# Attention scores of two heads on the two 64-row halves of the array, in plain fp32

### Which function is being tuned?

```python
qkv = inputs @ W_qkv
q, k, v = jnp.split(qkv, 3, axis=-1)          # each reshaped to (b, l, 16, 64)
score = jnp.einsum('bihd,bjhd->bijh', q, k) / D ** 0.5
masked_score = score * mask + 1e+30 * (mask - 1.0)     # causal
wmat = jax.nn.softmax(masked_score, axis=2)
out = jnp.einsum('bijh,bjhd->bihd', wmat, v).reshape(b, l, H * D)
return out @ W_out
```

### Which lines change?

The low halves of q and k and the zero-padded q go; q and k are copied once, by ScalarE, as fp32. A pair's scores are six plain fp32 matmuls: for each tile of rows one for the first head on array rows 0 to 63 and one for the second on rows 64 to 127, the two in separate banks (sA and tA for the first head, sB and tB for the second as wide and narrow banks). Both heads of a pair are masked one after the other. The transposes of a head go into the banks that the scores of its pair position have just left, so they wait for the masking, and the next scores wait for the copies of the transposes. UNITS has three places a pair in place of four. The output weights move behind probsT in memory.

```diff
-            def scores(h, b):
-                p = h // 2
-                pe.wait_ge(q_lo_taken, nth(b, NP, p))
-                pe.wait_ge(k_lo_taken, nth(b, NP, p))
-                if not (isinstance(b, int) and b == 0 and h == 0):
-                    pe.wait_ge(masked, b * (NT * H) + NT * h)
-                for t in (0, 2, 1):
-                    bk, o = score_bank[t]
-                    n = (FEW, 2 * TP, LP)[t]
-                    q = slice(t * TP, (t + 1) * TP)
-                    last = mm3(bk[0:TP, o:o + n], qz_hi[:, p % 2, h % 2, q], qz_lo[:, p % 2, h % 2, q],
-                               kk_hi[:, p % 2, 0:n], kk_lo[:, p % 2, 0:n], True, True)
-                last.then_inc(scores_done, 1)
+        wide, narrow = (sA, sB), (tA, tB)
+        def score_at(i, t):
+            return (narrow[i], 0) if t == 1 else (wide[i], 0 if t == 2 else L)
+        SCORE_TILES = (2, 0, 1)
...
+            def scores(p, b):
+                pe.wait_ge(q_taken, nth(b, NP, p))
+                pe.wait_ge(k_taken, nth(b, NP, p))
+                if not (isinstance(b, int) and b == 0 and p == 0):
+                    pe.wait_ge(masked, (b * NP + p) * (2 * NT))
+                if not (isinstance(b, int) and b == 0 and p < 2):
+                    pe.wait_ge(probsT_act, (b * NP + p) * 2 - 2)
+                    pe.wait_ge(probsT_dve, (b * NP + p) * 2 - 2)
+                for t in SCORE_TILES:
+                    n = (t + 1) * TP
+                    for i in range(2):
+                        bk, o = score_at(i, t)
+                        half = slice(i * HD, (i + 1) * HD)
+                        last = mm(bk[0:TP, o:o + n], qq[half, p % 2, t * TP:(t + 1) * TP], kk[half, p % 2, 0:n],
+                                  True, True)
+                    if t < 2:
+                        last.then_inc(scores_done, 1)
...
 # TensorE, transposes
                 pe.wait_ge(probs_ready, nth(b, H, h))
+                if after is not None:
+                    pe.wait_ge(masked, after)
...
 # ScalarE, take
                 if kind == "q":
-                    copy(qz_hi[0:HD, index % 2, 0, :], src[0:HD, 0:LP])
-                    copy(qz_hi[HD:, index % 2, 1, :], src[HD:, 0:LP]).then_inc(q_hi_taken, 1)
+                    copy(qq[:, index % 2, :], src[:, 0:LP]).then_inc(q_taken, 1)
                 elif kind == "k":
-                    copy(kk_hi[:, index % 2, :], src[:, 0:LP]).then_inc(k_hi_taken, 1)
+                    copy(kk[:, index % 2, :], src[:, 0:LP]).then_inc(k_taken, 1)
...
 # VectorE, take
-                if kind == "q":
-                    ve.wait_ge(q_hi_taken, count_of(kind, index, bb))
-                    for a, half in enumerate((slice(0, HD), slice(HD, 2 * HD))):
-                        last = V.tensor_tensor(qz_lo[half, index % 2, a, :], src[half, 0:LP],
-                                               qz_hi[half, index % 2, a, :].bitcast(F32), ALU.subtract)
-                    last.then_inc(q_lo_taken, 1)
-                elif kind == "k":
-                    ve.wait_ge(k_hi_taken, count_of(kind, index, bb))
-                    V.tensor_tensor(kk_lo[:, index % 2, :], src[:, 0:LP], kk_hi[:, index % 2, :].bitcast(F32),
-                                    ALU.subtract).then_inc(k_lo_taken, 1)
...
 # VectorE, one step of the list
                     if 0 in rels:
                         mask_max(2 * p, b)
+                        mask_max(2 * p + 1, b)
...
-                    if prel in rels:
-                        probs_T(2 * pp, pb)
                     for un in units_of(places[0], rels):
                         take(un, b)
                     if prel in rels:
-                        divide(2 * pp + 1, pb)
-                    for un in units_of(places[1], rels):
-                        take(un, b)
+                        probs_T(2 * pp, pb)
                     if 0 in rels:
-                        mask_max(2 * p + 1, b)
+                        divide(2 * p, b)
...
                     if prel in rels:
                         probs_T(2 * pp + 1, pb)
                     if 0 in rels:
-                        divide(2 * p, b)
+                        divide(2 * p + 1, b)
```

More of the change, by code:

```diff
@@ L59 @@
 UNITS = [
-    [[("q", 1, 0)], [], [("k", 1, 0), ("q", 2, 0), ("v", (0, 2), 0)], [("k", 2, 0)]],
-    [[("wout", 0, -1)], [], [("wout", 1, -1)], [("wout", 2, -1)]],
-    [[], [("q", 3, 0), ("conv", 0, 1)], [("k", 3, 0)], [("conv", 1, 1), ("conv", 2, 1)]],
[5 rows of a table removed]
+    [[("q", 1, 0)], [("k", 1, 0), ("q", 2, 0), ("v", (0, 2), 0)], [("k", 2, 0)]],
+    [[("wout", 0, -1)], [("wout", 1, -1)], [("wout", 2, -1)]],
+    [[("q", 3, 0), ("conv", 0, 1)], [("k", 3, 0)], [("conv", 1, 1), ("conv", 2, 1)]],
[5 rows of a table added]
 ]
@@ L130, in tower @@
         nT_lo = sb("nT_lo", [128, 2, LP], F32R)
[L132 to L135, removed]
+        qq = sb("qq", [128, 2, LP])
+        kk = sb("kk", [128, 2, LP])
         vv = sb("vv", [TP, 2, NT, D])
         probs = sb("probs", [TP, 4, 2 * L])
+        probsT = sb("probsT", [TP, 2, 2 * L])
         attention_end = cursor[0]
-        probsT = sb("probsT", [TP, 2, 2 * L])
+        wo_hi = sb("wo_hi", [128, NP, D], F32R)
+        wo_lo = sb("wo_lo", [128, NP, D], F32R)
+        wout_end = cursor[0]
         n2T_start = cursor[0]
         n2T = sb("n2T", [128, 2, L])
-        wo_hi = sb("wo_hi", [128, NP, D], F32R)
-        wo_lo = sb("wo_lo", [128, NP, D], F32R)
         h1 = sb("h1", [TP, 2 * NT * D])
@@ L185, in tower @@
         attn_start = cursor[0]
-        assert x_end - phase_start >= BLOCK * 4 and attention_end - phase_start >= 2 * BLOCK * 4
+        assert x_end - phase_start >= BLOCK * 4
+        assert attention_end - phase_start >= (BLOCK + WCOLS) * 4 and wout_end - phase_start >= 2 * BLOCK * 4
         aT_hi = sb("aT_hi", [128, NP, L], F32R)
@@ L229, in tower @@
         score_cols = {0: (0, TP), 2: (TP, 3 * TP), 1: (4 * TP, 2 * TP)}
-        FEW = 130
-        score_bank = {0: (sA, 0), 2: (sA, FEW), 1: (sB, 0)}
+        wide, narrow = (sA, sB), (tA, tB)
+        def score_at(i, t):
+            return (narrow[i], 0) if t == 1 else (wide[i], 0 if t == 2 else L)
+        SCORE_TILES = (2, 0, 1)
         xT_landed, x_landed = sem("xT_landed"), sem("x_landed")
@@ L242, in tower @@
         pe_done = {k: sem(f"pe_{k}") for k in PER_BATCH}
-        q_hi_taken, q_lo_taken = sem("q_hi_taken"), sem("q_lo_taken")
-        k_hi_taken, k_lo_taken, v_taken = sem("k_hi_taken"), sem("k_lo_taken"), sem("v_taken")
+        q_taken, k_taken, v_taken = sem("q_taken"), sem("k_taken"), sem("v_taken")
         nT_hi_taken, nT_lo_taken = sem("nT_hi_taken"), sem("nT_lo_taken")
@@ L279, in tower @@
         taken = {
-            "q": [q_lo_taken], "k": [k_lo_taken], "v": [v_taken], "wout": [wout_taken],
+            "q": [q_taken], "k": [k_taken], "v": [v_taken], "wout": [wout_taken],
             "nT2": [nT2_taken], "conv": [conv_taken], "nT": [nT_lo_taken],
@@ L639, in probs_T @@
                 ac.wait_ge(probsT_done, nth(b, H, h))
-                copy(probsT[:, h % 2, 0:L], tA[0:TP, 0:L]).then_inc(probsT_act, 1)
+                copy(probsT[:, h % 2, 0:L], wide[h % 2][0:TP, 0:L]).then_inc(probsT_act, 1)
             def split(b, k, rels):
@@ L657, in emit @@
                         copy(aT_hi[:, vp, :], pv[:, 0:L]).then_inc(aT_hi_made, 1)
+                    if 0 in rels:
+                        exps(2 * p, b)
                     for un in units_of(places[0], rels):
                         take(un, b)
-                    if 0 in rels:
-                        exps(2 * p, b)
                     if prel in rels:
                         probs_T(2 * pp, pb)
+                    if 0 in rels:
+                        exps(2 * p + 1, b)
                     for un in units_of(places[1], rels):
@@ L667, in emit @@
                         split(b, 2 * p, rels)
-                    for un in units_of(places[2], rels):
-                        take(un, b)
-                    if 0 in rels:
-                        exps(2 * p + 1, b)
                     if prel in rels:
                         probs_T(2 * pp + 1, pb)
-                    for un in units_of(places[3], rels):
+                    for un in units_of(places[2], rels):
                         take(un, b)
@@ L740, in _ @@
             V.memset(ones[:, :], 1.0)
-            for qz in (qz_hi, qz_lo):
-                V.memset(qz[HD:, :, 0, :].bitcast(F32), 0.0)
-                V.memset(qz[0:HD, :, 1, :].bitcast(F32), 0.0)
             V.memset(nT_hi[:, :, L:LP].bitcast(F32), 0.0)
@@ L772, in take @@
                 src = bank_of(unit)
-                if kind in ("v", "nT2"):
+                if kind in ("q", "k", "v", "nT2"):
                     return
@@ L776, in take @@
                 ve.wait_ge(pe_done[kind], count_of(kind, index, bb))
-                if kind == "q":
-                    ve.wait_ge(q_hi_taken, count_of(kind, index, bb))
```

(51 more changed lines are left out.)

### What did one profiled run look like?

How to read it: one execution, slowest core, us unless ns; L and a number is a source line. 1 busy time by engine, 2 the same in 40 slices (tenths; PEclk the granted TensorE clock), 3 DMA queues, 4 the chain that set the end, 5 groups by cost and what they waited for, 6 DMA issues and landing times.

```text
span 1124.6 us, 24696 instructions
## 1 busy us (share of the span) xinstructions
PE 1013.4 (90%) x6862; PEld 895.9 (80%) x6863; DVE 832.9 (74%) x2524; ACT 551.6 (49%) x1557; POOL 275.2 (24%) x227
## 2 busy tenths in 40 slices
PE   3399999989989989999998999997199999999996
PEld 2388898888889878888888889886178888888886
DVE  4779878878878987887887897874356666666664
ACT  2167556756665764765665576672022222222221
POOL 1524324143232332413314322211101111111111
PEclk7599999999999999999999999997599999999999
DMA  8145433434423523433343342446784757774110
GB/s 261 59 141 166 154 130 125 140 112 139 168 84 112 190 79 122 137 126 127 131 150 111 114 140 85 141 150 254 242 340 144 284 193 298 303 303 187 37 32 11
DMA packets 77909, 174.90 MB, mean 156 GB/s; under 512 B 11662, under 2 KB 34322, under 8 KB 74768
## 3 DMA queue, kind: packets, MB, share of 16 engines
q1 hardware_dynamic: 61488, 154.81, 39.1%
q0 software_dynamic: 7424, 11.15, 3.3%
q10 hardware_dynamic: 8928, 8.19, 2.5%
HBM read 110.54 MB, written 64.55 MB: 156 GB/s over the span
## 4 chain that ended last, share of the span: by engine, by line
PE 65%; DVE 17%; issue 7%; ACT 5%; DMA 3%; SPq 1%; POOL 0%; DVEq 0%; ACTq 0%; POOLq 0%
PE aux L1121 35%; PE sA L1121 10%; PE sB L1121 6%; PE pv L1261 6%; DVE probs L872 3%; DVE probs L883 3%; DVE qz_lo L780 3%; PE tA L1248 2%; ACT probs L634 2%; PE tB L1248 2%; DVE n L830 2%; DMA xs<-token_rows 1%; ACT qz_hi L598 1%; DMA bias<-in_conv_b 1%; PE tA L1335 1%
## 5 line engine op out<-in xcount | busy, mean ns | idle before, releaser
L634 ACT ACTIVATE probs<-probs,nmax 125x125 f32<-125x125 f32 (+2 forms) x384 | 189.0, 495 | 66.8 <-DVE nmax L872 66.2
L534 POOL TENSOR_TENSOR raw<-raw,raw_hi 128x512 fp32r<-128x512 f32 x96 | 125.6, 1308 | 223.3 <-ACT raw_hi L598 223.3
L883 DVE TENSOR_SCALAR probs<-probs,rinv 125x125 f32<-125x125 f32 (+2 forms) x384 | 153.5, 456 | 4.5
L692 ACT ACTIVATE sg<-gs 128x512 f32<-128x512 f32 x62 | 39.2, 632 | 199.0 <-DVE gs L1078 199.0
L872 DVE CUSTOM_DVE_ANT_0 probs<-sA,mask 125x125 f32<-125x125 f32 (+1 forms) x256 | 105.8, 413 | 24.8 <-issue 17.3
L1121 PE MATMUL aux<-nT_hi,wq_hi 128*128 128x376 f32 x256 | 93.6, 366 | 9.1 <-ACT n2T L598 4.7
L585 POOL DMA_INDIRECT out_rows<-yo,ids x31 | 30.2, 974 | 289.9 <-DVE yo L1096 289.9
L1261 PE MATMUL pv<-probsT,vv 125*64 125x375 f32 (+2 forms) x768 | 98.7, 392 | 1.9 <-ACT probsT L598 1.6
L1121 PE MATMUL sA<-kk_hi,qz_hi 128*125 128x130 f32 (+1 forms) x256 | 85.7, 335 | 14.7 <-DVE nmax L872 9.3
L1121 PE MATMUL aux<-ew,actT_hi 128*128 x496 | 95.7, 291 | 0.5 <-DVE ys L1090 0.5
L598 ACT ACTIVATE aT_hi<-pv 128x375 fp32r<-128x375 f32 x64 | 31.0, 484 | 132.1 <-PE pv L1261 132.1
(11 more groups left out here) (201 smaller groups left out, 2864.6 us busy)
## 6 DMA issues: line engine op xcount, KB each, us to landing
raw<-in_w SPq DMA_DIRECT2D x96, 256.0 KB, 3.3
expert_w_hi<-raw_hi SPq DMA_DIRECT2D x96, 256.0 KB, 2.0
expert_w_lo<-raw SPq DMA_DIRECT2D x96, 256.0 KB, 2.4
ew<-expert_w_hi SPq DMA_DIRECT2D x8, 3072.0 KB, 10.6
ew<-expert_w_lo SPq DMA_DIRECT2D x8, 3072.0 KB, 10.3
ew<-in_b SPq DMA_DIRECT2D x8, 1024.0 KB, 4.7
xT_in<-in_xT SPq DMA_DIRECT2D x8, 750.0 KB, 4.8
x_in<-in_x SPq DMA_DIRECT2D x8, 750.0 KB
```

What stands on the lines that cost most here:

```text
L534: pool.tensor_tensor(raw[:, i, :].bitcast(F32R), raw[:, i, :], raw_hi[:, i, :].bitcast(F32), ALU.subtract).then_inc(chunk_lo_made, 1)
L634: last = nc.scalar.activation(s, s, ACT.Exp, bias=nmax[:, h % 4, t:t + 1], scale=-1.0, accum_out=rsum[:, h % 4, t:t + 1])
L692: nc.scalar.activation(sg[:, j, :], gs[:, j, :], ACT.Sigmoid).then_inc(gated, 1)
L883: last = V.tensor_scalar(s, s, rinv[:, h % 4, t:t + 1], None, ALU.mult)
```

### What were the times without the change?

| what | before |
|---|---|
| time, median of 3 runs | 1121.77 us |
| span of the profiled execution | 1124.6 us |
| TensorE busy in the span | 1013.4 us (90%) |
| VectorE busy | 832.9 us (74%) |
| ScalarE busy | 551.6 us (49%) |
| GpSimd busy | 275.2 us (24%) |
| chain that ended last, by engine | PE 65%, DVE 17%, issue 7%, ACT 5%, DMA 3% |

### Did it help?

New time over old: 0.9386, so faster.

The changed kernel takes 1052.82 us, the median of four runs (1048.84 to 1053.5), against 1120.68 us for the kernel before in the same session. The ratio is 0.9386, with a 95% interval of 0.936 to 0.9413: 68 us less.

The account below looks back on a forecast made before the run. The prediction took TensorE to lead the attention, with VectorE close behind. From 1122 us it took 67 for paired scores and 15 for lighter VectorE and ScalarE work net of a tighter ring: 1040 us, range 1000 to 1095.

Parts of the forecast that it names:

- row halves run side by side as column halves do: In a pair's scores: two heads on array row halves overlap like the values' column halves, saving about 1.05 us a step.
- the strongest way to the other side: In a pair's scores: row halves do not overlap, costing 0.35 us more a pair; with the tighter ring, 1144 us.
- TensorE's 67 us: In the attention's 64 pair steps: paired scores save 1.05 us of TensorE each, all on the leading engine, 67 us.
- relief and ring would net 10 to 20 us: In the attention steps: less VectorE and ScalarE work, against a tighter ring, leaves 10 to 20 us more gain; 15 taken.
- tighter ring of waits: In the attention: transposes wait for the same step's masks, next scores for the transposes' copies; a cost without its own size.

### Why was the forecast right, and what in its sum was not?

**The time and the direction held.** The forecast was 1040 us, within 1000 to 1095; the kernel took 1052.8 us against 1120.7 before. The main cause is that the change takes work off TensorE and, in the same step, off VectorE and ScalarE, which set the pace in turn. The load taken off VectorE and ScalarE (three subtractions and one copy a pair, with their waits; the relief, for short) is worth 38 us by itself: with it alone in the old kernel the time was 1081.65 us. The other 29 us came with TensorE's shorter scores, net of what the new order (a pair at a time, in banks that scores and transposes share) costs; in the old order (a head at a time, in banks of their own), scores cut to about 1.7 us a pair gave 28. How the gain is split depends on what is taken first, and neither half does it alone. With the scores paired but the old load put back the kernel took 1165.2 us, 45 us more than before. With the relief but both heads on the same 64 rows it took 1133.8 us.

**That row halves run side by side as column halves do, held.** It was read from the values, whose pair on two column halves took 1.43 us. The scores of a pair take 1.47 us on two row halves, from about 2.5 us. On one half they took 2.74 us, and the whole kernel was 81 us longer, as 64 x 1.27 us make it. This was also the strongest way to the other side in the forecast, 1144 us if the halves did not overlap: a sound price, for a condition that did not hold.

**That all of TensorE's 67 us would come off the end, failed.** The step of the sum was "64 x 1.05 = 67 us, all of it on the leading engine". TensorE was busy for 95% of a window, but busy is not leading: of the chain of waits that ended last it held 65% before, and VectorE 17%. Even with the relief in place, where TensorE held 84%, 54 us less of its work (two fp32r products a score in place of three, in the old order) gave 28 us, 1081.65 to 1053.4 us: about half. The rest ran into waits for VectorE and ScalarE, whose shares of the chain rose from 6 to 8 and from 1 to 5%. In the one step of the changed kernel that was followed, the exponentials and copies on ScalarE fill the time from the masks to the next scores.

**That relief and ring would net 10 to 20 us, was too coarse, and that the two errors nearly cancelled is luck.** The forecast added 15 us for the relief less what the new order's tighter ring of waits costs; TensorE's term came out some 38 us too large, this one some 23 too small. The relief is worth 38 us in the old order and 112 us in the new one. In the new order the next scores wait for the copies of the transposes, and these stand on VectorE behind six masks and a division, so a longer list on VectorE reaches TensorE. With the three subtractions back on VectorE, and no other engine waiting for them, 132 us more of its busy time made the changed kernel 141 us longer, and the scores waited 83 us for VectorE's copies in place of 0.9. Not all of that is VectorE's own time. The granted clock of TensorE was 0.91 between 160 and 255 us in place of 1.00, and the same matmuls kept it busy for 985.7 us in place of 937.9; the forecast had no term for a clock that falls when TensorE waits.

What the ring itself costs at the load that is left is small: the old order with scores of about 1.7 us a pair took 1053.4 us, the new one with 1.47 us 1052.8 us. If the 0.23 us a pair counted at the half rate above, that is some 7 us (an estimate), of which 5 lie in the first batch (74.4 against 69.5 us). With scores of 2.7 to 2.9 us a pair it was 12 to 23 us, most of it in a first batch at a lower clock.

**Left open.** The relief was not divided between VectorE's subtractions, ScalarE's copy and the waits for them in the old order, the lower clock was not separated from the load that brings it, and pairing could not be tried in the old order, whose banks hold one head's scores at a time. The new place of the output weights in memory was not tried alone.

### What carries over to other kernels?

When two engines are each as busy as here (95% and 81 to 83% of a window), don't credit a saving on the fuller one in full: ask in which steps it rules, and price the relief of the other as a term of its own. A trade that shortens the matmuls and tightens a ring through another engine needs that engine's list to get shorter in the same change: with the old load in the new ring the kernel was 112 us slower than without it, part of it because TensorE's clock fell as it waited. Matmuls with 64 rows of contraction were worth pairing on the two row halves, with outputs in separate banks (the only form tried): 2.74 us of scores became 1.47 us. Unpaired, plain fp32 lost to three fp32r products, 1122.15 against 1081.65 us. And check a cost read as the distance between two starts against the engine's busy time: here it said 24 us where 40 came.

### What did the runs show of the hardware?

VectorE's work on SBUF operands can take several times as long when GpSimd works on tensors at the same time. In the changed kernel three divisions that took 0.87 us ten microseconds before took 3.01 us while GpSimd added the halves of the input (timeline; start, length, engine, line, operation):

```profile
451.75 0.87 DVE L872 TENSOR_SCALAR probs<-probs,rinv 125x125 f32<-125x125 f32 x3
...
460.79 1.87 POOL L338 TENSOR_TENSOR xsum<-x_in 125x768 f32<-125x768 f32 x1
...
461.91 3.01 DVE L872 TENSOR_SCALAR probs<-probs,rinv 125x125 f32<-125x125 f32 x3
...
462.74 1.97 POOL L340 TENSOR_TENSOR xsum<-xsum,bias 125x768 f32<-125x768 f32 x1
```

A subtraction of 64 rows by 376 columns took 546 ns on average with one operand in PSUM, and 729 ns with both operands in SBUF. Both operands in SBUF cost nothing by themselves: in the run with the subtractions put back on VectorE from SBUF copies, the 100 of 128 that had no GpSimd work beside them took 545 ns, and the 26 beside a tensor operation of GpSimd 1.45 us on average, the longest 2.10. With one operand in PSUM, 34 subtractions beside such an operation still took 544 to 549 ns on average. So q's subtractions from SBUF kept VectorE busy for 93.3 us, and those from PSUM, in the run with all of the old load put back, for 69.9: 23 of the 38 us by which the former run added more to VectorE (132 us) than the latter (831.0 - 736.5 = 94.5 us). The Trainium skill says in "GPSIMD Engine Reference", section Specifications, that GpSimd shares its SBUF interfaces with VectorE, with contention for VectorE instructions that have two SBUF inputs or are in a 2-port performance mode; the 1.45 against 0.545 us agrees.

VectorE also stood still for 3.23 us before the first mask of a batch, at 458.76 us in the changed kernel, over 2 us of it after that mask's scores had ended; the kernel before has the same gap, 3.12 us at 503.55. The gap lies where VectorE's loop over the batches jumps back. At each of its five jumps the trace has 2.75 to 2.88 us (2.72 to 2.85 in the kernel before) between the branch and VectorE's next instruction, and 0.2 us where the loop ends. GpSimd issues indirect DMAs in the same stretch, but the first comes at 456.51 us, 0.9 us after the branch at 455.59. Why this jump is slow, where ScalarE's at the same place in the list takes 0.2 us, isn't shown.
